# Mean and variance of the inner layer norms from VectorE's statistics instructions

## The diff under test

For the six inner norms (n = 1 to 6) of both tiles, TensorE turns the residual by a transpose instead of multiplying it with `centre`. VectorE reads the turned tile with `bn_stats` and folds the result into mean and variance with `bn_aggr`. ScalarE's logarithm reads the variance, VectorE's first small step adds epsilon to it, and the scaling subtracts the mean in the same instruction. ScalarE's squares remain in the first and last norm alone. All tables of beats have new numbers, a table `STATISTICS` is added, and in the first attention block some independent operations change places.

```diff
+        parts, moments = both("parts", [PARTS, 6]), both("moments", [PARTS, 2])
...
-                nc.tensor.matmul(psC[t][:, 128:256], normal_in(n, t), centre[:, :], start=True, stop=True).then_inc(centred[t], 1)
+                if 1 <= n <= LAYERS:
+                    nc.tensor.transpose(psC[t][:, 128:256], normal_in(n, t), ident[:, :]).then_inc(centred[t], 1)
+                else:
+                    nc.tensor.matmul(psC[t][:, 128:256], normal_in(n, t), centre[:, :], start=True, stop=True).then_inc(centred[t], 1)
...
-                act.wait_ge(centred[t], n + 1)
-                nc.scalar.activation(csq[t][:, :], psC[t][:, 128:256], ACT.Square, accum_out=var[t][:, :]).then_inc(csq_done[t], 1)
-                act.wait_ge(csq_done[t], n + 1)
-                nc.scalar.activation(log_var[t][:, :], var[t][:, :], ACT.Ln, bias=eps[:, 0:1], scale=1.0 / DIM).then_inc(logged[t], 1)
+                if 1 <= n <= LAYERS:
+                    act.wait_ge(moments_done[t], n)
+                    nc.scalar.activation(log_var[t][:, :], moments[t][:, 1:2], ACT.Ln, bias=eps[:, 0:1]).then_inc(logged[t], 1)
+                else:
+                    act.wait_ge(centred[t], n + 1)
+                    nc.scalar.activation(csq[t][:, :], psC[t][:, 128:256], ACT.Square, accum_out=var[t][:, :]).then_inc(csq_done[t], 1)
...
+            def statistics(n, t):
+
+                dve.wait_ge(centred[t], n + 1)
+                nc.vector.bn_stats(parts[t][:, :], psC[t][:, 128:256]).then_inc(parts_done[t], 1)
+                dve.wait_ge(parts_done[t], n)
+                nc.vector.bn_aggr(moments[t][:, :], parts[t][:, :]).then_inc(moments_done[t], 1)
+
             def dev_step(n, t, i):
...
-                    dve.wait_ge(csq_done[t], n + 1)
-                    op = nc.vector.tensor_scalar(x, var[t][:, :], 1.0 / DIM, EPS, ALU.mult, ALU.add)
+                    if 1 <= n <= LAYERS:
+                        dve.wait_ge(moments_done[t], n)
+                        op = nc.vector.tensor_scalar(x, moments[t][:, 1:2], EPS, None, ALU.add)
...
-                if n <= LAYERS:
+                if 1 <= n <= LAYERS:
+                    nc.vector.tensor_scalar(xn[t][:, :], psC[t][:, 128:256], moments[t][:, 0:1], rdev[t][:, 0:1], ALU.subtract, ALU.mult).then_inc(xn_done[t], 1)
+                elif n == 0:
                     nc.vector.tensor_scalar(xn[t][:, :], psC[t][:, 128:256], rdev[t][:, 0:1], None, ALU.mult).then_inc(xn_done[t], 1)
```

The tables, of which three rows of the middle layers show the kind (columns are tile 0 and tile 1; a table has a line each for the first, the middle and the last layer):

```diff
 RESID = (
...
-    (7760, 6408),
+    (6453, 6458),
...
+STATISTICS = (
...
+    (6992, 6464),
...
 NORMAL = (
...
-    (8061, 6805),
+    (7374, 6978),
```

More of the change, by code:

```diff
@@ L71 @@
 PROJECT_QK = (
[3 rows of a table removed]
[3 rows of a table added]
 PROJECT_V = (
-    ((-133, -80), (-2372, -1631)),
-    ((901, 1414), (709, 1417)),
-    ((1210, 2032), (-185, 35)))
+    ((-2880, -546), (-4339, -2676)),
+    ((703, 833), (51, 1375)),
+    ((824, 1602), (-473, -450)))
 TURN_QK = (
[3 rows of a table removed]
[3 rows of a table added]
 MASK = (
-    ((-79, 579), (-962, 2254)),
-    ((2583, 2952), (1505, 4032)),
-    ((2100, 3505), (1411, 1618)))
+    ((-412, -152), (-970, 2208)),
+    ((2347, 2348), (1474, 4190)),
+    ((1694, 1768), (1211, 1351)))
 SCORE = (
-    ((125, 1330), (-156, 3099)),
@@ L89 @@
-    ((3334, 3734), (2984, 4041)),
-    ((2276, 3639), (1619, 2710)))
+    ((-396, 986), (-130, 2285)),
+    ((3155, 3710), (3605, 4195)),
+    ((1826, 3439), (1424, 2283)))
 SHIFT = (
-    ((-1448, -223), (2594, 3551)),
-    ((2739, 5357), (4225, 5503)),
-    ((3973, 6369), (4151, 4215)))
+    ((-1317, -1285), (-852, 2912)),
+    ((3690, 5219), (4151, 4978)),
+    ((4144, 5650), (4052, 4539)))
 TURN_P = (
-    ((597, 1935), (2035, 3336)),
-    ((3744, 3828), (4024, 4344)),
-    ((2714, 4033), (2712, 4091)))
+    ((-216, 1845), (2223, 3978)),
@@ L99 @@
+    ((3728, 4187), (4231, 4261)),
+    ((1895, 4282), (2285, 3795)))
 PV = (
-    ((1333, 2133), (3256, 5614)),
-    ((3825, 4015), (4141, 5411)),
-    ((2912, 4578), (3962, 7154)))
+    ((1386, 2158), (3089, 4352)),
+    ((3863, 5283), (4244, 5249)),
+    ((1919, 4520), (3773, 5954)))
 TURN_C = (
-    ((2128, 2137), (3667, 6119)),
-    ((4010, 5949), (4457, 6153)),
-    ((4459, 6399), (4224, 7168)))
+    ((2154, 2172), (4022, 6242)),
+    ((5278, 6242), (4274, 6133)),
+    ((4292, 6088), (3802, 7184)))
@@ L107 @@
 WO_AT = (
-    ((2192, 2497), (6227, 6238)),
-    ((6170, 6304), (6224, 6234)),
-    ((5777, 9454), (7169, 7170)))
+    ((2990, 3823), (6367, 6372)),
+    ((6262, 6478), (6360, 6362)),
+    ((6063, 9470), (7185, 7190)))
 CENTRE = (
-    (4482, 6293),
-    (6430, 6478),
-    (9464, 7177))
+    (4502, 6484),
+    (6500, 6458),
+    (9480, 7193))
 TURN_XN = (
-    (5581, 6918),
-    (6463, 6974),
-    (9479, 7700))
+    (5445, 6818),
+    (6548, 6710),
+    (9495, 7236))
 UP = (
-    ((5661, 5684), (7840, 7852)),
@@ L121 @@
-    ((6663, 6676), (7631, 7635)),
-    ((9993, 10009), (7738, 9737)))
+    ((5751, 6204), (7290, 7467)),
+    ((6561, 6564), (7215, 7255)),
+    ((10230, 10611), (8255, 9631)))
 DOWN = (
-    (6013, 8227),
-    (6821, 7730),
-    (12709, 11342))
+    (6447, 7944),
+    (7266, 7256),
+    (12111, 10663))
 SQUARE = (
[3 rows of a table removed]
[3 rows of a table added]
 STORE_V = (
-    ((924, 2730), (612, 2447)),
-    ((956, 2689), (946, 1565)),
-    ((1682, 2139), (482, 500)))
+    ((-367, 4370), (2154, 2640)),
+    ((487, 869), (1046, 2893)),
+    ((932, 1736), (111, 307)))
@@ L135 @@
 STORE_QK = (
[3 rows of a table removed]
[3 rows of a table added]
 EXP = (
-    ((4175, 5092), (3106, 3728)),
-    ((3857, 4097), (3121, 3771)),
-    ((2786, 3719), (1686, 1937)))
+    ((4585, 5361), (4042, 4141)),
+    ((5175, 5297), (3569, 4100)),
+    ((2514, 3031), (1497, 2432)))
 STORE_P = (
-    ((4724, 5120), (3705, 3887)),
-    ((3858, 5377), (3509, 4149)),
-    ((2793, 3898), (1935, 1948)))
+    ((4900, 5366), (4087, 4789)),
+    ((5241, 5442), (3626, 4249)),
+    ((2545, 3153), (2204, 2911)))
 STORE_C = (
-    ((5150, 5375), (4015, 5299)),
@@ L149 @@
-    ((5388, 5399), (4461, 4578)),
-    ((3991, 4443), (2541, 2898)))
+    ((5845, 6323), (4929, 5724)),
+    ((5448, 5677), (4260, 5756)),
+    ((4151, 5712), (3928, 3936)))
 SQUARE_DEV = (
-    (5931, 6644),
-    (5829, 6521),
-    (5203, 10162))
+    (6356, 6425),
+    (6356, 6439),
+    (6579, 4694))
 GELU = (
-    (6167, 8160),
-    (6263, 7659),
-    (13755, 11466))
+    (6777, 6679),
+    (6531, 7025),
+    (12078, 11150))
 ROTATE = (
[3 rows of a table removed]
[3 rows of a table added]
 SUM_SQUARES = (
[3 rows of a table removed]
[3 rows of a table added]
 MAX = (
-    ((-1558, -1342), (-177, 3393)),
@@ L169 @@
-    ((2735, 5303), (4219, 5496)),
-    ((3871, 6366), (4151, 4211)))
+    ((-1611, -1291), (-855, 2897)),
+    ((3686, 3897), (4151, 4568)),
+    ((4007, 5555), (3362, 4100)))
 SUM_WEIGHTS = (
-    ((-1445, -110), (2732, 3674)),
-    ((5357, 6302), (5420, 5887)),
-    ((6278, 6420), (4177, 4412)))
+    ((-1298, -1246), (611, 3239)),
+    ((5219, 6433), (4225, 5260)),
+    ((5382, 5789), (4054, 4634)))
 RECIP = (
-    ((-1397, -87), (2764, 3683)),
-    ((5363, 6325), (5443, 6019)),
-    ((6372, 6456), (4213, 4413)))
+    ((-1297, -1239), (2105, 3249)),
@@ L179 @@
+    ((5238, 6437), (5096, 5266)),
+    ((5398, 6345), (4620, 4650)))
 NORM_CTX = (
-    ((-223, 132), (3675, 5253)),
-    ((5364, 6328), (5982, 6134)),
-    ((6405, 6509), (4399, 4413)))
+    ((-1280, 1220), (3259, 5716)),
+    ((5242, 6440), (5259, 5829)),
+    ((5517, 6901), (4631, 4650)))
 RESID = (
-    (5061, 6372),
-    (7760, 6408),
-    (6725, 4496))
+    (4388, 6263),
+    (6453, 6458),
+    (6946, 4729))
+STATISTICS = (
+    (4398, 6270),
+    (6992, 6464),
+    (6952, 5403))
 NORMAL = (
-    (5929, 6768),
@@ L189 @@
-    (8061, 6805),
-    (8195, 6610))
+    (5193, 6980),
+    (7374, 6978),
+    (9019, 7063))
 GAIN = (
-    (5939, 7007),
-    (8084, 6986),
-    (9230, 7160))
+    (5366, 7020),
+    (7376, 7015),
+    (9455, 7171))
 HIDDEN = (
-    (5981, 7693),
-    (8329, 7361),
-    (9454, 7163))
+    (5928, 7028),
+    (7554, 7296),
+    (9470, 7179))
 OUT = (
-    (5987, 7740),
-    (8347, 7767),
-    (9460, 11567))
+    (6454, 7707),
+    (7706, 8061),
+    (9476, 11134))
 ADD = (
[3 rows of a table removed]
[3 rows of a table added]
 SCALE_QK = (
[3 rows of a table removed]
-LAST_CENTRE = (6004, 6929)
@@ L212 @@
-LAST_SQUARE_DEV = (6116, 3856)
-LAST_NORMAL = (8374, 12139)
[3 rows of a table added]
+LAST_CENTRE = (6474, 6367)
+LAST_SQUARE_DEV = (6933, 4647)
+LAST_NORMAL = (8942, 13212)
 LAST_TILES = (1, 0)
 GUARD = (
-    ((-6591, -2479), (40, 4166)),
-    ((3609, 5240), (3724, 4487)),
-    ((-369, 1316), (5832, 8780)))
+    ((-7582, -3153), (-1122, 2107)),
+    ((1681, 6480), (6690, 6889)),
+    ((1920, 3484), (6967, 10607)))
 GUESS_NORM = (
-    ((579, 2786), (1780, 2406)),
-    ((48, 2782), (970, 1815)),
-    ((813, 1983), (458, 497)))
+    ((-303, 4075), (2276, 2672)),
+    ((476, 2760), (1588, 3088)),
```

(79 more changed lines are left out.)

## What the kernel has to compute

```python
def ffn_layer(x, g, bln, W1, b1, W2, b2):
    mu = x.mean(-1, keepdims=True)
    var = ((x - mu) ** 2).mean(-1, keepdims=True)
    xn = (x - mu) / jnp.sqrt(var + 1e-05) * g + bln
    hg = xn @ W1 + b1
    a, gate = jnp.split(hg, 2, -1)
    return a * jax.nn.gelu(gate, approximate=False) @ W2 + b2
...
x = _layernorm(x + _L0_attn_ref(x, ...), axis=-1)
for i in range(DEPTH):      # 6
    x = attn_layer(shift_tokens(x), Wqkv[i], q_scale[i], k_scale[i], Wo[i]) + x
    x = ffn_layer(shift_tokens(x), ln_g[i], ln_b[i], W1[i], b1[i], W2[i], b2[i]) + x
x = _layernorm(x, axis=-1)  # of x plus the six layers' result
```

## Where the time went without the edit

| | |
|---|---|
| time, median of 3 | 308.46 us (289.11 to 308.66) |
| profiled execution | 288.59 us |
| its span, slowest core | 286.8 us (cores: 285.5 to 286.8) |
| TensorE matmul busy | 265.6 us (93%) |
| VectorE busy | 219.0 us (76%) |
| ScalarE busy | 216.7 us (76%) |
| GpSimd busy | 149.6 us (52%) |
| granted TensorE clock, mean | 1.000 |

### Its profile

The page is one execution under the profiler, slowest core; times in us unless marked ns, Lnnn a source line. Parts: engine busy times, 40 slices in busy tenths (PEclk is TensorE's granted clock), DMA queues, the critical chain, the costliest instruction groups (busy, mean ns, idle before and its releaser), DMA issues.

```text
span 286.8 us, 7501 instructions; the slowest of 8 cores (285.5 to 286.8 us)
## 1 busy us (share of the span) xinstructions
PE 265.6 (93%) x2775; PEld 188.0 (66%) x2792; DVE 219.0 (76%) x484; ACT 216.7 (76%) x528; POOL 149.6 (52%) x213
## 2 busy tenths in 40 slices
PE   8999998799899998999998999989999899989983
PEld 7655572468756686755786556866558775557983
DVE  0478638985788987799966989877999669987665
ACT  3698757886769976699967799766998759897464
POOL 9500285994047980269920679602799107894020
PEclk9999999999999999999999999999999999999999
DMA  6999800517002757005782028750059000284000
GB/s 143 281 318 290 271 4 0 128 41 204 2 1 66 175 130 234 0 2 137 197 192 106 2 56 223 197 156 1 1 147 240 16 2 0 65 227 119 3 0 18
DMA packets 18180, 31.52 MB, mean 110 GB/s; under 512 B 2912, under 2 KB 4704, under 8 KB 18144
## 3 DMA queue, kind: packets, MB, share of 16 engines
q1 hardware_dynamic: 18000, 31.01, 39.8%
q10 hardware_dynamic: 144, 0.04, 0.1%
HBM read 19.89 MB, written 0.13 MB: 70 GB/s over the span
## 4 chain that ended last, share of the span: by engine, by line
PE 66%; ACT 11%; DVE 8%; POOL 7%; issue 5%; DMA 2%; SPq 0%; DVEq 0%; ACTq 0%; POOLq 0%
PE psT L762 9%; PE psC L824 8%; PE psA L750 6%; PE psB L750 4%; PE psB L806 4%; PE psB L786 4%; PE psC L762 4%; PE psC L756 3%; POOL arena L573 3%; PE psA L786 3%; PE psC L666 3%; PE psA L833 2%; POOL arena L599 2%; ACT L893 2%; PE psT L842 2%
## 5 line engine op out<-in xcount | busy, mean ns | idle before, releaser
L573 POOL TENSOR_TENSOR arena<-arena 128x512 f32<-128x512 f32 x48 | 61.1, 1273 | 74.1 <-DVE arena L1205 74.0
L599 POOL TENSOR_TENSOR arena<-arena,rn 128x512 f32<-128x512 f32 x48 | 49.8, 1042 | 2.4
L762 PE MATMUL psT<-ident,arena 128*128 128x128 f32 x288 | 42.3, 276 | 2.2 <-POOL arena L599 2.0
L762 PEld LDWEIGHTS psT<-ident,arena 128*128 128x128 f32 x288 | 32.3, 141 | 15.7 <-POOL arena L599 6.2
L893 ACT ACT_TABLE_LOAD x25 | 32.1, 1283 | 1.6 <-PEq L1349 1.2
L1211 DVE TENSOR_REDUCE n<-arena 128x8 f32<-128x512 f32 x48 | 31.6, 677 | 0.6 <-ACT arena L984 0.5
L1001 ACT COPY kT<-psT 64x512 f32<-64x512 f32 x48 | 27.9, 580 | 1.9 <-PE psT L762 1.7
L750 PE MATMUL psA<-wqkv,XS 128*128 128x512 f32 x48 | 25.6, 618 | 1.9 <-DVE XS L1267 1.5
L750 PE MATMUL psB<-wqkv,XS 128*128 128x512 f32 x48 | 25.1, 608 | 0.6 <-DVE arena L1205 0.6
L824 PEld LDWEIGHTS psC<-arena,rest 128*128 128x128 f32 x192 | 23.2, 192 | 2.6 <-issue 2.6
L756 PE MATMUL psC<-wqkv,XS 128*128 128x512 f32 x48 | 24.5, 593 | 0.1
(11 more groups left out here) (125 smaller groups left out, 599.4 us busy)
## 6 DMA issues: line engine op xcount, KB each, us to landing
wqkv<-wqkv_dram SPq DMA_DIRECT2D x36, 256.0 KB, 5.0
Vw<-arena SPq DMA_DIRECT2D x72, 128.0 KB, 2.4
rest<-rest_dram SPq DMA_DIRECT2D x12, 256.0 KB, 5.3
rest<-rest_dram SPq DMA_DIRECT2D x6, 341.0 KB, 6.4
Vw<-arena SPq DMA_DIRECT2D x24, 64.0 KB, 2.1
rest<-rest_dram SPq DMA_DIRECT2D x6, 192.0 KB, 4.3
scales<-scales_dram SPq DMA_DIRECT2D x1, 768.0 KB, 12.5
arena<-vw_dram SPq DMA_DIRECT2D x2, 256.0 KB, 7.4
```

Source lines behind the costliest of these rows:

```text
L573: nc.gpsimd.tensor_tensor(qs[t][j], qs[t][j], qc[t][j % 2], ALU.add).then_inc(added[t], 1)
L599: nc.gpsimd.tensor_tensor(heads(qs[t][j]), heads(qs[t][j]), rn[t][:, HALF_HEADS * j:HALF_HEADS * j + HALF_HEADS].unsqueeze(2) .to_broadcas ...
L762: mm = nc.tensor.transpose(bank[:, 128 * c:128 * c + 128], source[:, 128 * c:128 * c + 128], ident[:, :])
```

## Expected

TensorE was taken to bound the kernel, with 66% of the chain of waits. Path and stream terms between +0.7 and -1.3 us, and -0.5 us for the new order, led from the first level (288.59 us profiled) to 288.0 us, range 282 to 309.

## Measured

New time over old: 1.026, so slower.

The changed kernel took 1.026 times as long as the kernel before, 95% interval 1.015 to 1.038. The medians of four executions each, 297.85 us (295.57 to 313.94) and 299.15 us (289.11 to 308.66), hide that: some executions of either kernel lie 16 to 19 us higher with one die at a lower clock, and all ratios, intervals and times further down leave such executions out. The profiled execution took 297.51 us, with a span of 295.6 us on its slowest core.

The account below looks back on a forecast made before the run.

Parts of the forecast that it names:

- the path of a tile's norm would change by +0.06 us: Six inner norms, each tile: 0.55 us of statistics and aggregation replace 0.38 and 0.11 us; times 12, +0.7 us.
- both engines have idle time, so the moved work is free: Whole kernel: ScalarE is relieved of 5.6 us and VectorE gains 6.6 us; both have idle time.
- TensorE's stream would shrink by 1.3 us and that this might count: Centring products of the inner norms: one of two passes goes, 12 x 0.11, or 1.3 us off TensorE's stream.
- the new order has no price in the rows and gives -0.5 us: Order of all engines' work: no measured row prices it; put at -0.5 us, with a wide spread.
- the strongest way to slower: Inner norms: statistics and small steps each wait behind a 0.69 us VectorE operation; 12 waits add 8 us, giving 297 us.
- The range: Whole kernel: 282 to 309 us, also holding the second level, at which two of three executions lay.

## Review

### Why the prediction was wrong

The forecast was 288.0 us, 0.6 us under the profiled execution of the kernel before, with a chance of 0.66 for less than 2% either way. The kernel took 1.026 times as long (1.015 to 1.038): slower beyond doubt, though on which side of 2% isn't settled. The main cause of the measured slowdown is that the statistics stand on VectorE, in the norm's chain, where ScalarE's squares ran beside VectorE's rotation products. With the new arithmetic alone in the old order of the engines the kernel took 4.2% more (3.7 to 4.7); the new order brought that down to 2.6% (1.5 to 3.8). In the changed kernel each middle layer's two norms take 0.96 us longer and the layer 0.95 us.

- *That the path of a tile's norm would change by +0.06 us*: this is the step that failed. Its terms were nearly right. The statistics took 0.30 us (put at 0.35), the aggregation 0.18 us (put at 0.20), the square with its read 0.40 us (put at 0.38), one pass of TensorE less gave 0.16 us (put at 0.11); only the scaling's second operand, 0.06 us, was left out. But the sum treated instructions as a chain that nothing interrupts. In the middle layers the path grew by 0.20 us for tile 0 and 0.76 us for tile 1. For tile 1 0.72 us of it is one wait: two products of together 1.2 us, which ran during centring and squares before, now stand behind the statistics and ahead of the refinement. For tile 0 the statistics wait 0.4 us behind a reduction.
- *That both engines have idle time, so the moved work is free*: wrong where it counts. VectorE is busy 76% of the span, but adding the two instructions to the kernel before, with nothing reading them, cost 1.6% (1.2 to 2.1).
- *That TensorE's stream would shrink by 1.3 us and that this might count*: its matmuls were busy 1.0 us less on core 2 (267.6 to 266.6 us), and the time shows nothing of it, as TensorE waited more than it saved.
- *That the new order has no price in the rows and gives -0.5 us*: it does two things. Beside the new arithmetic it takes a middle layer from 40.17 to 39.83 us. And it puts three weight loads ahead of V's transfers, which cost the slowest cores of the profiled execution about 2.2 us; with the loads behind, the second die's cores came down from 293.7 to 295.6 us to 291.2 to 293.0 us. The time of the whole with the loads behind, 1.022 times the kernel before in two executions, isn't told apart from 1.026.
- *That the strongest way to slower is VectorE being in the middle of a 0.69 us operation, 12 times, 297 us*: the changed kernel took 295.57 to 298.18 us, and waits behind such operations are the measured kind. Yet the number is near by accident. When tile 1's turned result lands VectorE is idle (0.42 us); the small steps wait, behind products that the order puts there. The norms account for about 4.6 us of the 8.8 us by which the slowest core is longer; 2.2 us are V's transfers, 1.5 us a fall of TensorE's clock in the last layer, and 0.5 us lie ahead of the first layer, within the spread of the cores.
- *The range*, 282 to 309 us, was so wide that it held the time whatever the mechanism.

What stays open: in the changed kernel four turns of q, which wait for GpSimd, stand on TensorE ahead of the turn of tile 1's scaled norm, and that norm is only 0.18 us later than they are. Shortening the norm by 0.5 us didn't shorten the layer (40.1 against 39.83 us), and whether another order of TensorE would make this arithmetic pay wasn't tried.

### What to carry to other kernels

Before moving an operation to another engine, look at the timeline of one pass: what does the engine that takes the work do in just those tenths of a microsecond? An operation that runs beside another engine's work can cost less than a replacement of the same length that has to take turns with that work, and a share of idle time over the span says nothing of it. When an order of instructions changes together with the arithmetic, run each alone, since they can hide each other; and look at the transfer queue too, where a load that waits for a late event holds back the short transfers behind it: here they were issued at 132.8 us with the loads ahead and at 128.1 us with the loads behind.

### What was not expected of the hardware

- A short idle time can be followed by a fall of TensorE's clock, not always. After 2.03 us of idle, ahead of which TensorE was busy, four of eight cores fell to 1.2 GHz for about 3.4 us and four didn't. With the new order and the old arithmetic the idle time was 2.7 us and seven of eight fell; with the new arithmetic in the old order it was 1.63 us, and 11 of 32 passes fell; where it was cut to 1.15 us, with a second of 0.55 us behind it, one of eight fell. A fall made the layer 1.5 us longer. That the gate falls back to half its pulses when TensorE idles is what the Trainium skill states, TensorE: Matmul & The Clock Gate, section Part 1: The HAM clock gate; the four cores at 0.50 after 2.03 us agree, and the other four show that the same idle time can pass without it.
- A transfer of V within SBUF, 1.9 to 5.3 us from issue to landing on core 4 before, took 1.9 to 7.4 us with three weight loads ahead in the queue (median 4.0), and 1.9 to 3.9 us once these stood behind (median 2.4).
